# Recut loads, an identity made on the chip, a last step on a third engine and new orders in an eight-core transformer kernel

### What does this kernel compute?

```python
x = x + xattn0(layernorm(x), ctx)      # 16 heads of 8, rope on q and k, softmax over 128 keys
x = x + experts(layernorm(x))          # product-key experts, below
x = x + xattn1(layernorm(x), ctx)      # head h sees every STRIDE[h % 4]-th key, strides 1, 2, 4, 8
x = x + int8_product(layernorm(x))     # rows scaled to 127, rounded, times a rounded matrix

# experts: 8 heads, 2 x 32 keys of 128, 1024 experts, the best 16 pairs
q = (x_norm @ wq).reshape(B, T, 8, 2, 128)
sim = einsum('bthpd,hkpd->pbthk', q, keys)
s1, i1 = top_k(sim[0], 16); s2, i2 = top_k(sim[1], 16)
final_scores, pk = top_k(s1[..., :, None] + s2[..., None, :], 16)
hidden = gelu(einsum('btd,bthkd->bthk', x_norm, expert_down[idx])) * relu(final_scores)
out = einsum('bthk,bthkd->btd', hidden, expert_up[idx])
```

### Which lines change?

Loads: the query and key weights come as two loads and the rope table as two; the later tiles of x and the columns go to ScalarE's queue; the identity is made by GpSimd instead of loaded. `whole` is gone: all 32 blocks pass `steep` and `finish`, and 6 of the last steps are on GpSimd. `scores_c` and `weigh_c` handle four groups in one call, with each of the four score groups in a bank of its own (PSUM is now one tensor of eight banks). The residual matmuls of stage b are a step of their own. The order of every engine, the PSUM banks and the split of small copies between ScalarE and VectorE are new. The diff, cut to its core:

```diff
-SUMMED_BY_VECTOR = ((0, 0), (1, 5), (2, 1), (2, 3), (2, 5), (2, 6), (3, 2), (3, 5), (3, 7))
-WHOLE_BY_VECTOR = ((0, 0), (0, 2), (1, 0), (2, 4), (3, 1), (3, 3))
-FINISHED_BY_VECTOR = ((0, 0), (0, 2), (1, 0), (1, 4), (2, 2), (2, 3), (2, 4), (3, 1), (3, 3), (3, 4), (3, 5), (3,
-    6), (3, 7))
+SUMMED_BY_VECTOR = ((1, 1), (1, 3), (2, 0), (2, 1), (2, 5), (2, 6), (2, 7))
+FINISHED_BY_VECTOR = ((0, 1), (0, 2), (0, 3), (0, 5), (0, 7), (1, 0), (1, 1), (1, 3), (2, 2), (2, 7), (3, 0),
+    (3, 3), (3, 4), (3, 5), (3, 6), (3, 7))
+FINISHED_BY_POOL = ((1, 2), (1, 4), (1, 7), (2, 1), (2, 3), (2, 5))
...
         def _(sp):
             sp.dma_start(a_x[:, 0, :], x[:, 0, :]).then_inc(S["x_first"], 16)
-            sp.dma_start(wt[:, 0:SLOTS_QK, :], w_qk).then_inc(S["w_qk_in"], 16)
-            sp.dma_start(const[:, C_ID:C_ID + P], table[:, C_ID:C_ID + P]).then_inc(S["const_in"], 16)
-            sp.dma_start(a_x[:, 1:, :], x[:, 1:, :]).then_inc(S["x_rest"], 16)
-            sp.dma_start(cols[:, 0:COLS], columns).then_inc(S["columns_in"], 16)
+            sp.dma_start(wt[:, WK0:SLOTS_QK:2, :], w_qk[:, WK0:SLOTS_QK:2, :]).then_inc(S["wk_in"], 16)
+            sp.dma_start(rope_t[:, :, 1, :], rope_d[:, :, 1, :]).then_inc(S["rope_k_in"], 16)
+            sp.dma_start(wt[:, WQ0:SLOTS_QK:2, :], w_qk[:, WQ0:SLOTS_QK:2, :]).then_inc(S["wq_in"], 16)
+            sp.dma_start(rope_t[:, :, 0, :], rope_d[:, :, 0, :]).then_inc(S["rope_q_in"], 16)
             sp.dma_start(router_t[:, :, :], router).then_inc(S["router_in"], 16)
...
         def _(act):
             act.dma_start(ctx_t[:, 0, :], ctx[:, 0, :]).then_inc(S["ctx_first"], 16)
-            act.dma_start(const[:, C_COS:C_ALL], table[:, C_COS:C_ALL]).then_inc(S["mask_in"], 16)
+            act.dma_start(const[:, C_MASK:C_ALL], table[:, C_MASK:C_ALL]).then_inc(S["mask_in"], 16)
+            act.dma_start(cols[:, 0:COLS], columns).then_inc(S["columns_in"], 16)
+            act.dma_start(a_x[:, 1:, :], x[:, 1:, :]).then_inc(S["x_rest"], 16)
+            act.dma_start(ctx_t[:, 1:, :], ctx[:, 1:, :]).then_inc(S["ctx_rest"], 16)
             act.dma_start(wt[:, SLOTS_QK:SLOTS_A, :], w_vo).then_inc(S["w_vo_in"], 16)
-            act.dma_start(ctx_t[:, 1:, :], ctx[:, 1:, :]).then_inc(S["ctx_rest"], 16)
...
             def scores_c(t, *free):
...
-                for i in range(2):
-                    if i == 1:
-                        pe.wait_ge(S["c_score"], 2 * t + 1)
-                    for b in range(2):
-                        g = 2 * b + i
-                        last = pe.matmul(at(SCORES_C_AT[t] + b, W1, i * W1), c_qt[32 * g:32 * g + 32, t, :],
-                                         c_kbd[32 * g:32 * g + 32, t, 0:W1], start=True, stop=True)
-                    last.then_inc(S["c_score"], 1)
+                for g in range(GROUPS):
+                    last = pe.matmul(at(SCORES_C_AT[t] + g, W1), c_qt[32 * g:32 * g + 32, t, :],
+                                     c_kbd[32 * g:32 * g + 32, t, 0:W1], start=True, stop=True)
+                last.then_inc(S["c_score"], 1)
...
-            def weigh_c(t, q, *free):
-                pe.wait_ge(S["c_exp"], 2 * t + q + 1)
+            def weigh_c(t, *free):
+                pe.wait_ge(S["c_exp"], 2 * t + 2)
...
                 for part in range(2):
                     for dens in range(2):
-                        for g in (2 * q, 2 * q + 1):
+                        for g in range(GROUPS):
...
         def _(pool):
...
+            pool.wait_ge(S["ones_ready"], 1)
+            pool.affine_select(ident, ones[:, :], pattern=[[-1, P]], compare_op=ALU.is_equal, fill=0.0, base=0,
+                               channel_multiplier=1).then_inc(S["ident_ready"], 1)
...
+            def finish(t, h):
+                pool.wait_ge(S["b_steep"], EH * t + h + 1)
+                pool.tensor_scalar(slot(t, h), slot(t, h), b_nthr[:, t, h:h + 1], b_thr[:, t, h:h + 1], ALU.max, ALU.add)\
+                    .then_inc(S["b_w_pool"], 1)
```

TensorE's order, in its parts that move most (the first attention's start, and the second attention's first tiles):

```diff
-            queries_a(0)
-            values_a(0, ("a_rotated_k", 1))
-            values_a(1, ("a_rotated_q", 1))
+            queries_a(0, ("a_rotated_k", 1))
+            values_a(0)
             scores_a(0)
...
+            scores_c(0, ("b_gelu", 7))
             experts(1, 7)
...
+            turn_largest_c(0)
             experts(2, 1)
+            scores_turned_c(0, ("b_gelu", 8), ("b_sum_vector", 7))
             experts(2, 2)
+            less_largest_c(0)
...
+            weigh_c(0)
...
+            output_c(0)
             experts(3, 0)
             experts(3, 1)
+            scores_c(1, ("x2_by_scalar", 2))
+            feed_forward(2)
+            turn_largest_c(1)
             experts(3, 2)
+            scores_turned_c(1, ("c_nmt_by_scalar", 1))
             experts(3, 3)
+            less_largest_c(1)
```

More of the change, by code:

```diff
@@ L74 @@
[L74 to L88, removed]
@@ L90 @@
-SUMMED_BY_VECTOR = ((0, 0), (1, 5), (2, 1), (2, 3), (2, 5), (2, 6), (3, 2), (3, 5), (3, 7))
-WHOLE_BY_VECTOR = ((0, 0), (0, 2), (1, 0), (2, 4), (3, 1), (3, 3))
-FINISHED_BY_VECTOR = ((0, 0), (0, 2), (1, 0), (1, 4), (2, 2), (2, 3), (2, 4), (3, 1), (3, 3), (3, 4), (3, 5), (3,
-    6), (3, 7))
+TURN_RHS_AT = 0
+KEY_WEIGHTS_AT = 1
+TURN_KEY_WEIGHTS_AT = 7
+OUTPUT_BIAS_AT = 1
+KEYS_C_AT = (1, 6)
+VALUES_C_AT = 1
+KEYS_A_AT = (1, 0)
+VALUES_A_AT = (7, 6)
+ROWS_A_AT = (7, 4, 2, 5)
+QUERIES_A_AT = (1, 4, 2, 0)
@@ new lines @@
+SCORES_A_AT = ((4, 2), (6, 4), (2, 4), (4, 2))
+TURN_LARGEST_A_AT = (3, 7, 3, 3)
+TURNED_A_AT = ((0, 2), (4, 2), (6, 4), (0, 6))
+WEIGHED_A_AT = (0, 1, 6, 0)
+TURN_HEADS_A_AT = (1, 1, 1, 4)
+OUTPUT_ROWS_A_AT = (6, 1, 5, 6)
+ROWS_B_AT = (6, 6, 1, 7)
+HIDDEN_AT = ((0, 2), (7, 1), (5, 5), (7, 1))
+SIMILARITIES_AT = (7, 4, 0, 6)
+EXPERTS_AT = (2, 2, 6, 0)
+OUTPUT_A_AT = (6, 0, 5, 7)
+FEED_FORWARD_AT = (4, 4, 3, 7)
+ROWS_C_AT = (7, 1, 2, 2)
+QUERIES_C_AT = (5, 5, 6, 2)
+SCORES_C_AT = (4, 4, 2, 0)
+TURN_LARGEST_C_AT = (5, 7, 0, 6)
@@ new lines @@
+TURNED_C_AT = ((2, 0), (6, 4), (0, 4), (2, 0))
+WEIGHED_C_AT = (5, 3, 5, 1)
+OUTPUT_C_AT = (2, 7, 6, 2)
+ROWS_D_AT = (0, 3, 7, 6)
+PRODUCT_D_AT = (4, 0, 1, 6)
+TAKEN_BY_VECTOR = {"a_xt": (2,), "a_nmt": (1, 3), "a_ht": (), "a_ot": (2,), "b_xt": (0, 2), "b_sim": (0,), "x2": (),
+    "c_xt": (2,), "c_qt": (0, 1, 3), "c_nmt": (0, 2), "x3": (), "d_yqt": ()}
+SUMMED_BY_VECTOR = ((1, 1), (1, 3), (2, 0), (2, 1), (2, 5), (2, 6), (2, 7))
+FINISHED_BY_VECTOR = ((0, 1), (0, 2), (0, 3), (0, 5), (0, 7), (1, 0), (1, 1), (1, 3), (2, 2), (2, 7), (3, 0),
+    (3, 3), (3, 4), (3, 5), (3, 6), (3, 7))
@@ L199, in build, with side_by_side @@
         d_out = sb("d_out", [P, TILES, P])
-        pairs = [stack.enter_context(nc.psum_tensor("pair" + str(k), [P, 2 * BANK], F32)) for k in range(4)]
+        banks = stack.enter_context(nc.psum_tensor("banks", [P, 8 * BANK], F32))
         def at(b, n=P, o=0):
-            return pairs[b // 2][:, BANK * (b % 2) + o:BANK * (b % 2) + o + n]
+            return banks[:, BANK * b + o:BANK * b + o + n]
+        def side_by_side(b, of, n=BANK):
+            return banks[:, BANK * b:BANK * (b + of)].rearrange("p (b n) -> p b n", b=of)[:, :, 0:n]
@@ L215, in build @@
[L215 to L219, removed]
@@ L603, in _ @@
             less_largest_a(0)
-            queries_a(1, ("a_rotated_k", 2))
+            scores_a(1, ("a_v_ready", 1))
+            key_weights(("a_exp", 1))
+            weigh_a(0, 0)
+            weigh_a(0, 1)
             rows_a(2)
[L606 to L611, removed]
-            queries_a(3)
-            turn_heads_a(0)
-            turn_rhs(("a_rotated_q", 3))
@@ L615, in _ @@
[L615 to L625, removed]
+            turn_key_weights(("a_max", 3))
+            rows_a(3, ("a_max", 4))
+            turn_heads_a(0)
@@ L626, in _ @@
+            queries_a(2)
+            turn_largest_a(1, ("sim_ready", 1))
+            output_rows_a(0)
+            output_bias()
+            output_a(0, ("a_ot_by_scalar", 1))
+            scores_turned_a(1, ("a_rotated_q", 3), ("a_xt_by_scalar", 3))
+            less_largest_a(1)
+            rows_b(0)
+            queries_a(3)
             similarities(0)
-            hidden(0, 0)
-            scores_a(2, ("a_exp", 3))
-            hidden(0, 1, ("a_exp", 4))
+            values_a(1)
+            scores_a(2, ("a_exp", 4))
@@ L630, in _ @@
             weigh_a(1, 0)
             weigh_a(1, 1)
-            scores_turned_a(2, ("a_max", 5), ("b_gelu", 1))
+            hidden(0, 0, ("a_rotated_q", 4))
             turn_heads_a(1)
+            hidden(0, 1, ("a_max", 5))
             turn_largest_a(2)
-            output_bias()
+            output_rows_a(1)
+            scores_turned_a(2)
             less_largest_a(2)
-            output_rows_a(1)
+            output_a(1)
             keys_c(0)
-            output_a(1)
-            scores_a(3, ("a_exp", 5), ("bias_ready", 1))
@@ L641, in _ @@
-            weigh_a(2, 0, ("a_exp", 6))
+            weigh_a(2, 0)
             weigh_a(2, 1)
-            keys_c(1, ("c_kbd_ready", 1))
```

(376 more changed lines are left out.)

203 lines of the change are left out of this document (75 added, 128 removed).

### What did one profiled run look like?

The page is one execution under the profiler, slowest core; times in us unless marked ns, Lnnn a source line. Parts: engine busy times, 40 slices in busy tenths (PEclk is TensorE's granted clock), DMA queues, the critical chain, the costliest instruction groups (busy, mean ns, idle before and its releaser), DMA issues.

```text
span 141.8 us, 3727 instructions; the slowest of 8 cores (139.6 to 141.8 us)
## 1 busy us (share of the span) xinstructions
PE 120.3 (85%) x1381; PEld 97.1 (68%) x1381; DVE 109.4 (77%) x438; ACT 86.2 (61%) x126; POOL 78.2 (55%) x115
## 2 busy tenths in 40 slices
PE   0069999999999999448989849999999899999961
PEld 0056478685866878238977749999689686788730
DVE  6223759835967699999999999899999914587783
ACT  2102044338586399999999599997796433430431
POOL 6259055423999799974999979619803011020420
PEclk9999999999999999995999986999999999999995
DMA  5799500000000000000000000000000000000002
GB/s 59 199 343 306 203 5 0 2 7 0 5 0 5 0 7 0 0 2 5 0 0 0 0 2 5 0 0 0 5 0 0 0 5 2 0 5 5 0 0 74
DMA packets 2465, 4.43 MB, mean 31 GB/s; under 512 B 400, under 2 KB 1680, under 8 KB 2320
## 3 DMA queue, kind: packets, MB, share of 16 engines
q1 hardware_dynamic: 1872, 3.54, 8.6%
q10 hardware_dynamic: 576, 0.66, 1.7%
HBM read 3.94 MB, written 0.26 MB: 30 GB/s over the span
## 4 chain that ended last, share of the span: by engine, by line
PE 53%; ACT 17%; DVE 15%; issue 8%; DMA 5%; POOL 1%; SPq 0%; DVEq 0%; ACTq 0%; POOLq 0%
ACT b_w L849 7%; PE pair L467 7%; DMA wt<-w_qk_dram 5%; PE pair L565 4%; ACT b_w L854 4%; DVE b_w L1404 4%; PE pair L374 4%; PE pair L403 3%; PE pair L394 3%; DVE b_w L1389 3%; DVE b_w L1399 3%; PE pair L415 2%; PE pair L542 2%; PE pair L329 2%; PE pair L552 2%
## 5 line engine op out<-in xcount | busy, mean ns | idle before, releaser
L1109 POOL TENSOR_TENSOR b_w<-b_sim 128x1024 f32<-128x1024 f32 x23 | 45.4, 1995 | 5.6 <-DVE b_sim L1232 5.6
L467 PE MATMUL pair<-const,b_w 128*128 128x128 f32 x256 | 33.6, 291 | 5.6 <-DVE b_w L1399 3.1
L467 PEld LDWEIGHTS pair<-const,b_w 128*128 128x128 f32 x256 | 31.1, 151 | 8.5 <-DVE b_w L1399 4.3
L849 ACT ACTIVATE b_w<-b_w,b_nthr 128x1024 f32<-128x1024 f32 x26 | 28.2, 1140 | 2.4 <-DVE b_nthr L1383 2.4
L1075 POOL TENSOR_TENSOR variance<-mean_var,epsilon 128x1 f32<-128x1 f32 x13 | 3.4, 260 | 40.6 <-DVE mean_var L1270 40.6
L854 ACT ACTIVATE b_w<-b_w,b_thr 128x1024 f32<-128x1024 f32 x19 | 20.8, 1139 | 0.0
L1305 DVE TENSOR_REDUCE a_nm<-pair 128x8 f32<-128x1024 f32 x8 | 9.4, 1219 | 4.3 <-PE pair L374 4.3
L1389 DVE TENSOR_TENSOR b_w<-pair,b_sim 128x1024 f32<-128x1024 f32 x9 | 10.8, 1212 | 0.0
L1399 DVE SCALAR_TENSOR_TENSOR b_w<-b_w,b_thr 128x1024 f32<-128x1024 f32 x6 | 10.8, 1814 | 0.0
L455 PEld LDWEIGHTS pair<-rows_t,down_t 128*128 128x128 f32 x64 | 7.8, 191 | 2.9 <-issue 2.1
L818 ACT ACTIVATE a_pt<-pair 128x1024 f32<-128x1024 f32 x8 | 7.8, 1018 | 3.0 <-PE pair L403 3.0
(11 more groups left out here) (189 smaller groups left out, 271.8 us busy)
## 6 DMA issues: line engine op xcount, KB each, us to landing
b_w<-router_dram SPq DMA_DIRECT2D x1, 1280.0 KB, 10.3
down_t<-down_dram SPq DMA_DIRECT2D x1, 512.0 KB, 12.3
up_sb<-up_dram SPq DMA_DIRECT2D x1, 512.0 KB, 12.9
wt<-w_last_dram SPq DMA_DIRECT2D x1, 320.0 KB, 12.3
const<-table_dram ACTq DMA_DIRECT2D x1, 258.0 KB, 6.8
wt<-w_qk_dram SPq DMA_DIRECT2D x1, 256.0 KB, 6.6
out_dram<-d_out SPq DMA_DIRECT2D x4, 64.0 KB, 1.6
a_x<-x_dram SPq DMA_DIRECT2D x1, 192.0 KB, 7.4
```

The costliest lines, as they stand in the source:

```text
L467: last = pe.matmul(at(EXPERTS_AT[t] + c // 4, P, c % 4 * P), slot(t, h)[:, c * P:(c + 1) * P], ident, start=(h == 0 and c % 4 == 0), stop= ...
L849: act.activation(slot(t, h), slot(t, h), ACT.Prelu, bias=b_nthr[:, t, h:h + 1], alpha=STEEP)\
L1109: pool.tensor_tensor(slot(t, h).rearrange("p (i j) -> p i j", j=NKEY), b_sim[:, t, 2 * h, :].unsqueeze(2).to_broadcast([P, NKEY, NKEY]), b ...
```

### What were the times without the change?

| what | value |
|---|---|
| time, median of 3 runs | 148.55 us (142.48, 149.23, 148.55) |
| span of the profiled execution | 141.8 us on the slowest core, 139.6 to 141.8 over the eight |
| TensorE (PE) busy | 120.3 us, 85% |
| VectorE (DVE) busy | 109.4 us, 77% |
| ScalarE (ACT) busy | 86.2 us, 61% |
| GpSimd (POOL) busy | 78.2 us, 55% |
| chain that ended last, by engine | PE 53%, ACT 17%, DVE 15%, issue 8%, DMA 5%, POOL 1% |
| `steep` on ACT | 26 of 1140 ns |
| `finish` on ACT | 19 of 1139 ns |
| `finish` on DVE | 7 of 829 ns |
| `vector_sums` on DVE | 9 of 1212 ns |
| mean granted TensorE clock | 0.966 of full on the slowest core |

### Did it help?

The kernel now needs 7.0% more time.

| | before | after |
|---|---|---|
| time, median | 148.89 us (142.48 to 150.77, 4 runs) | 152.84 us (152.65 to 153.27, 4 runs) |
| ratio after / before | | 1.0696, 95% interval 1.0625 to 1.0768 |
| profiled execution: time, span | 142.48 us, 141.8 us | 152.85 us, 151.0 us |

Some executions of the kernel before fell in a slower state of the chip, and its median with them, so the ratio is of undisturbed runs, with 142.48 us for before. The plain quotient of 152.84 and 142.48 us is 1.073, inside the interval of the ratio.

The account below looks back on a forecast made before the run. Weight loads bound the start, ScalarE and VectorE the middle (GpSimd likely next), TensorE the end. Gains of 2 + 1 + 4 + 4 = 11 us off 142.5 gave 131.5, set at 133 us for stalls; range 127 to 140.

Parts of the forecast that it names:

- six last steps, which I put at 1 to 2 us each: Middle: six last steps moved to GpSimd; with two more sums of 2.0 us, 10 to 16 us more on its 78 us.
- the likely new limit: Middle: GpSimd, with 10 to 16 us more work on 78 us, was expected to become the engine that bounds it.
- the end of the middle: End of the stretch of 32 weight blocks: given only 1 us of gain beyond the start's 2 us.
- about 5 us less forecast: Middle, VectorE: six whole steps of 1.81 us and two sums dropped, nine last steps of 0.83 us added.
- The start: 2 us forecast: Start, where TensorE waits until 7.8 us for weights: key weights 128 KB ahead, identity without a load, 2 us gained.
- The end: 8 us forecast: Second attention behind 111 us: 4 us from weighing four groups in one call, about 4 us from work moved earlier.
- two terms of 4 us: End: weighing a tile in 1 us instead of 2; second attention of tile 0 and most of tile 1 into middle gaps.
- My strongest slower case: GpSimd, at 2 us a last step with roots queued behind sums, holds up TensorE: 146 us; slower had chance 0.04.

### Why was the prediction wrong?

I forecast 133 us against 142.5 us; the measured ratio was 1.0696, 152.84 us. **The main cause is the price of the last step on GpSimd** (`finish`: a maximum and an addition with the threshold over a block of 128x1024). The six of them take 3.86 us each, 23.1 us together, in a stretch where GpSimd has no room. With only these six instructions cut to 8 of 1024 columns, every order and wait kept, the kernel took 135.15 us instead of 152.84 us; with the six on ScalarE, at 1148 ns each, it took 136.96 us, against 143.66 us for the kernel before on the same chip. So the other parts of the change, the new orders among them, leave the kernel 4.5% faster than before as soon as these six instructions are off GpSimd (6.7 us, where 9.5 us were forecast for the whole).

- **The step that failed: "six last steps, which I put at 1 to 2 us each".** No row priced this instruction on GpSimd; the upper bound is the length of its two-input sum (2.0 us for 128x1024). But the last step is another form, one input with two operations and two per-partition operands, and at 3.86 us it took nearly twice the sum. The same instruction takes 829 ns on VectorE in the kernel before, which told nothing of GpSimd. So GpSimd got 27 us more of such work than before (23.1 us, and 4 us for two more sums), not 10 to 16. The Trainium skill, "GPSIMD Engine Reference", section "Engine selection", calls one-input elementwise work there roughly line rate and two-input work about half of VectorE's speed. The measurement decides here: the one-input step was slower (3.86 us) than the two-input sum (2.0 us, against 1.21 us for VectorE's sum), and with one operation it still took 2.99 us.
- **From price to time.** I did name GpSimd as the likely new limit, and then gave the end of the middle, the stretch of the blocks, a gain of 3 us (2 from the start and 1 more). An engine named as the limit, with 10 to 16 us more work, should have been given that work in the sum. The last transposes of blocks ended 17.7 us later than before (129.9 against 112.3 us). Even with the six steps nearly free they ended at 111.7 us, 0.6 us earlier than before, so the 3 us weren't there either.
- **VectorE: about 5 us less forecast, none came.** Its sums, whole steps and last steps went from 27.4 us to 29.5 us, and its busy time from 109.4 to 110.1 us. The 16 last steps took 1327 ns in the mean, not 0.83 us. The last section shows why.
- **The start: 2 us forecast, none on the slowest core.** There the key product did start 2 us earlier (5.89 instead of 7.89 us), but the first scores began at 13.23 us instead of 13.04. The query product waited until 9.33 us for the second half of the weights, and was done at 10.5 us. VectorE's rotation of the queries then waited for their rope table, now the fifth load of its queue, until 12.22 us. The 2 us were read on the slowest core, whose weights landed last of all (at 7.8 us) before. Over all eight cores the median start of the key product went from 6.6 to 5.8 us, and that of the first scores from 11.8 to 11.3 us. With the six steps cut short, on ScalarE, or with one operation each, the latter was 11.5, 11.8 and 12.1 us, around the old value.
- **The end: 8 us forecast, 8.5 us came, with luck in it.** Behind the last transposes 21.1 us remain instead of 29.6, and 21.1 to 21.2 us in the runs with the steps cut short, on ScalarE, and with one operation. The sum had two terms of 4 us. Weighing four groups in one call did take 1 us a tile (32 records in 0.98 to 1.01 us up to the next step, at full clock, against 16 in 1.00 us for half a tile that stood alone). But where two old halves stood back to back they already overlapped (48 records in 1.95 us), so all four tiles took 6.3 us before, not 8. The one call saves 2.3 us, not 4. The other 6.2 us, by difference, go to work moved ahead of the last transposes and to the new orders, where I had 4; no run splits them.
- **The other way round.** My strongest slower case named the right engine at 2 us a step, with normalising roots queued behind sums, and gave 146 us a share in a 4% chance. The roots were the smaller part: VectorE waited 6.4 us in all for them (2.0 us before), and 3.0 us with the same queue but the six steps cut short. The price was 3.86 us, and 4% for an unpriced instruction on the nearly full engine was too little.
- **Added to it: TensorE's clock.** TensorE stood still for 4.92 us up to 109.24 us, waiting for a last step of GpSimd, and its granted clock was 0.50 (1.2 GHz) from 108 to 114 us; a block's transposes took 1.97 us there and 1.04 to 1.09 us at full clock. The run with the steps cut short kept 1.00 throughout on its profiled core. The Trainium skill, "TensorE: Matmul & The Clock Gate", section "The HAM clock gate", says that the clock is set by how busy the array has been lately; the traces agree, as it fell during that standstill. TensorE's busy time was 118.6 us, and 114.8 us in the run with the steps cut short, so an estimate of what the lower clock added is 3.8 us of its work. How much of the 17.7 us this makes was not separated by a run.

TensorE's wait and clock in the kernel after (timeline, window); the weighing of a tile in the run with the steps cut short, and of three halves in the kernel before (chain of waits):

```profile
109.24 1.97 PE L472 MATMUL banks<-const,b_w 128*128 128x128 f32 x8 [4.92 <-POOL b_w L1117]
```

```profile
108.00:114.00 6.00, 4.76 (x45) 4.05 (x45) 3.59 (x11) 1.15 (x1) 6.00 (x4) 0.50 0.01 3
```

```profile
94.16 1.01 PE banks L563 x32
```

```profile
125.91 1.95 PE pair L565 x48
```

VectorE's rotation of the queries in the kernel after, with its idle time before it (timeline):

```profile
12.22 0.42 DVE L1299 TENSOR_TENSOR b_cg<-banks,const 128x256 f32<-128x256 f32 x1 [3.80 <-DMA const<-table_dram]
```

### What carries over to other kernels?

Before work is moved to another engine, price that very instruction there, at its form and size; a row of another form isn't a bound. When an engine is the likely new limit, its added work goes into the sum whole, less only the idle time that lies where the work comes due. A change of many parts can hide a gain: here 8.5 us came in one stage, and one move of six instructions cost twice that.

### What did the runs show of the hardware?

VectorE's last step took from 0.78 to 2.48 us in the kernel after, and GpSimd's sums set how long. Timelines of the kernel after, VectorE, then GpSimd (start us, us; xN runs of N instructions are one line):

```profile
49.68 2.20 DVE L1410 TENSOR_SCALAR b_w<-b_w,b_nthr,b_thr 128x1024 f32<-128x1024 f32 x1
...
96.66 0.78 DVE L1410 TENSOR_SCALAR b_w<-b_w,b_nthr,b_thr 128x1024 f32<-128x1024 f32 x1
...
109.31 2.31 DVE L1410 TENSOR_SCALAR b_w<-b_w,b_nthr,b_thr 128x1024 f32<-128x1024 f32 x1
...
124.07 0.81 DVE L1410 TENSOR_SCALAR b_w<-b_w,b_nthr,b_thr 128x1024 f32<-128x1024 f32 x1 [0.33 <-ACT b_w L848]
```

```profile
48.96 2.36 POOL L1109 TENSOR_TENSOR b_w<-b_sim 128x1024 f32<-128x1024 f32 x1
...
76.80 1.91 POOL L1109 TENSOR_TENSOR b_w<-b_sim 128x1024 f32<-128x1024 f32 x1
...
94.77 7.53 POOL L1117 TENSOR_SCALAR b_w<-b_w,b_nthr,b_thr 128x1024 f32<-128x1024 f32 x2
...
109.16 14.03 POOL L1109 TENSOR_TENSOR b_w<-b_sim 128x1024 f32<-128x1024 f32 x7
```

Begun during a sum (109.31 us; the sum runs from 109.16 us for 1.91 us), the step ends 0.55 us behind that sum's end and takes 2.31 us; with GpSimd idle (124.07 us) it takes 0.81 us. The step of 49.68 us, begun during the sum of 48.96 us, again ends 0.56 us behind it. The other way round a sum that meets a running last step takes 2.36 us instead of 1.91. That is how 16 last steps came to 1327 ns in the mean, against 829 ns for the seven before, about 8 us of VectorE's time that my sum had at 0.83 us each. The Trainium skill, "SBUF — State Buffer", section "Who interferes with whom", says that VectorE in a 2-port mode and GpSimd take one shared pair of ports for a whole instruction, and that the later one is blocked. The waits beside sums agree with it, though the step ends 0.55 us behind the sum, less than the 0.81 us that it takes alone. Beside GpSimd's last steps the trace agrees only in part. The step at 96.66 us ran in the middle of one (94.77 to 98.53 us) at 0.78 us, with no wait, and so it was on five of the eight cores. On the other three the step began 0.24 to 0.30 us before the end of GpSimd's and ended 0.55 us behind it. In the run with one operation instead of two on GpSimd, the step began 0.6 to 1.0 us before the end and was held up on all eight cores, in most to 1.50 us. Why the one in the middle goes free is open.
